# A fused vision encoder on one core: the class token's 128 equal rows as an expert tile of their own

**Profiler page.** How to read it: one execution, slowest core, us unless ns; L and a number is a source line. 1 busy time by engine, 2 the same in 40 slices (tenths; PEclk the granted TensorE clock), 3 DMA queues, 4 the chain that set the end, 5 groups by cost and what they waited for, 6 DMA issues and landing times.

```text
span 484.5 us, 6610 instructions
## 1 busy us (share of the span) xinstructions
PE 418.6 (86%) x2005; PEld 305.3 (63%) x2005; DVE 280.0 (58%) x641; ACT 153.6 (32%) x407; POOL 186.3 (38%) x305
## 2 busy tenths in 40 slices
...
## 3 DMA queue, kind: packets, MB, share of 16 engines
...
## 4 chain that ended last, share of the span: by engine, by line
PE 68%; DVE 7%; DMA 6%; POOL 6%; SPq 6%; issue 3%; ACT 2%; POOLq 0%; ACTq 0%; DVEq 0%
PE pKV L782 16%; PE pConv L852 13%; PE pM L782 11%; PE pM L1095 7%; PE pXm L838 3%; PE pT L795 2%; DMA sorted_rows<-pay,sloti 2%; PE pHT L788 2%; DMA bc_aq<-in_L_ffn_act_scale 2%; DMA arena<-in_L_ffn_W 2%; PE pXm L1083 2%; PE pHT L1083 2%; PE pConv L1083 2%; PE pXl L1083 2%; PE pT L788 2%
## 5 line engine op out<-in xcount | busy, mean ns | idle before, releaser
L852 PE MATMUL pConv<-cwT,xTm 128*128 128x256 f32 x288 | 76.4, 393 | 0.8 <-ACT pe_sb L510 0.8
L782 PE MATMUL pKV<-la_wkv,xhT 128*128 128x512 f32 x144 | 67.8, 593 | 0.3 <-ACT pay L558 0.3
L852 PEld LDWEIGHTS pConv<-cwT,xTm 128*128 128x128 f32 x288 | 53.5, 198 | 15.4 <-issue 10.0
L1095 PE MATMUL pM<-arena,kv 128*128 128x256 f32 x208 | 47.1, 379 | 0.0
...
L1095 PEld LDWEIGHTS pM<-arena,kv 128*128 128x128 f32 x208 | 38.5, 190 | 4.7
L516 ACT ACTIVATE xhT<-pHT,vecT 128x128 f32<-128x128 f32 x72 | 29.1, 457 | 33.5 <-PE pKV L782 31.4
L681 POOL TENSOR_TENSOR red_sum<-red_sum,pe_sb 128x256 f32<-128x256 f32 x32 | 26.2, 818 | 33.4 <-ACT pe_sb L510 33.4
L782 PEld LDWEIGHTS pKV<-la_wkv,xhT 128*128 128x128 f32 x144 | 25.6, 190 | 19.9 <-issue 19.2
L1193 DVE BATCH_NORM_STATS2 bnp<-pe_sb 128x6 f32<-128x256 f32 x36 | 15.2, 421 | 37.4 <-ACT pe_sb L510 37.0
L670 POOL COPY xp<-arena 128x588 f32<-128x588 f32 x36 | 25.7, 719 | 28.3 <-PE pXl L838 23.5
L625 ACT ACTIVATE kv<-pXl,kv 128x128 f32<-128x128 f32 x26 | 8.1, 364 | 86.0 <-PE pXl L1083 86.0
...
## 6 DMA issues: line engine op xcount, KB each, us to landing
...
w_qkv<-in_L_attn_W_qkv SPq DMA_DIRECT2D x1, 768.0 KB, 10.4
...
```

What stands on the lines that cost most here:

```text
L782: ins = pe.matmul(dst, lhs(k), w[:, k, n0:n1], start=(k == 0), stop=(k == KC - 1))
L852: ins = pe.matmul(pConv[:, 0:C], l, cwT[0:k, c, :], start=(c == 0), stop=(c == NCH - 1))
L1095: ins = pe.matmul(yb[b][:, 0:C], hT[:, c, :], w2b[b][:, c, :], start=(c == 0), stop=(c == FC - 1))
```

**Timings so far.**

| | kernel before |
|---|---|
| median of 3 runs | 488.81 us |
| the profiled execution, its time | 486.63 us |
| its span in the profile | 484.5 us |
| TensorE busy | 418.6 us, 86% |
| VectorE / GpSimd / ScalarE busy | 280.0 / 186.3 / 153.6 us |
| mean granted TensorE clock | 0.932 |
| TensorE busy in 60 to 240 us | about 99% |
| TensorE busy in 300 to 320, 320 to 340, 340 to 360 us | 12.53, 15.70, 4.14 us |
| DMA share in 402 to 474 us, where the tiles run | 0.94 to 1.07, 317 to 372 GB/s |
| TensorE busy in the same | 12.0 of each 12 us, but the first |

**Task.**

```python
h = concatenate([broadcast_to(cls_tok, (128, 1, 256)), tok(x)], axis=1)   # 128 x 6 x 256
h = h + attn0(layernorm(h))        # causal: token 0 sees itself alone
h = h + ternary_ffn(layernorm(h))
h = h + attn1(layernorm(h))        # a recurrence over the tokens
h = h + experts(layernorm(h))

def experts(x):
    keys = einsum('btd,d->bt', x, wr) + br
    e = mod(floor(keys), 8)
    # row by row: relu(x @ W1[e] + b1[e]) @ W2[e] + b2[e], W1 is 8 x 256 x 1024, W2 is 8 x 1024 x 256
```

**Patch.** The class token (t = 0) leaves the routing. Its key is floored alone (`K0`) as soon as its row is there, one expert index is read from it, and that expert's weights are loaded into the buffer of tile 0 while the patches are still being worked on. Four new kinds of steps, `E0` (turn the rows), `E1` (hidden layer), `E2` (output) and `E3` (residual), run inside the ordered lists. The other 640 rows need NT = (640 - 8) // 128 + 8 = 12 tiles and five scatters. SyncE's first transfers come in another order, and all four lists are laid out anew.

```diff
-NT = (P * S - E) // P + E
+T0 = 1
+NS = S - T0
+NT = (P * NS - E) // P + E
+NPAIR = (NT - 3) // 2
+NLAST = range(2 + 2 * NPAIR, NT)
...
 ORDER = {                      # "pe", before and after, the first steps
-XT.0 P1.0 XT.1 CA.0 CB.0 XT.2 CA.1 CB.1 XT.3 Z3.0 CA.2 XT.4 CB.2 HT.0 S1.0 CA.3 CB.3 XT.5 HT.1 CA.4 KV.0 CB.4 Z5.0 CA.5 Z4.0 CB.5 XT.6 P2.0 C1.0 KV.1
+XT.0 P1.0 CA.0 XT.1 CB.0 XT.2 CA.1 CB.1 XT.3 Z3.0 XT.4 CA.2 HT.0 CB.2 KV.0 XT.5 CA.3 HT.1 CB.3 KV.1 CA.4 XT.6 CB.4 HT.2 S1.0 P2.0 Z4.0 XT.7 CA.5 HT.3
...
+CB.32 KV.28 W5.2 XT.35 CA.33 CB.33 W6.2 HT.29 CA.34 E0.0 CB.34 W7.2 S1.3 HT.30 CA.35 KV.29 S2a.3 S2b.3 KV.30 HT.31 CB.35 S3.2 KV.31 HT.32 E1.0 S4.2
+KV.32 W1.3 S3.3 W2.3 S4.3 HT.33 E1.1 S5.2 E1.2 KV.33 HT.34 E1.3 S6.2 KV.34 HT.35 E2.0 S5.3 E2.1 S6.3 KV.35 E2.2 S7.2 E2.3 S7.3 S8d.2 S8a.2 S8b.2 S8c.2
...
@@ SyncE, the first transfers
+            sp.dma_start(la_wkv[:, :, :], wsrc("L0_tok_la_wkv")).then_inc(s["wkv_in"], 16)
             load_strip(1)
             for t, n, name in first_weights[0:1]:
-                sp.dma_start(t, wsrc(n)).then_inc(wt_in[name], 16)
-            sp.dma_start(la_wkv[:, :, :], wsrc("L0_tok_la_wkv")).then_inc(s["wkv_in"], 16)
-            for t, n, name in first_weights[1:6]:
                 sp.dma_start(t, wsrc(n)).then_inc(wt_in[name], 16)
             load_strip(2)
...
+            sp.dma_start(tw_raw.bitcast(I32), ap["L0_ffn_ternary_weight"].rearrange("(k p) n -> p k n", p=P)).then_inc(s["tern_in"], 16)
+            for t, n, name in first_weights[6:] + first_weights[1:6]:
+                sp.dma_start(t, wsrc(n)).then_inc(wt_in[name], 16)
             for n, src, w in bc_names:
                 sp.dma_start(bc[n][:, :], everywhere(ap[src])).then_inc(s["bcs_in"], 16)
-            sp.dma_start(tw_raw.bitcast(I32), ap["L0_ffn_ternary_weight"].rearrange("(k p) n -> p k n", p=P)).then_inc(s["tern_in"], 16)
-            for t, n, name in first_weights[6:]:
-                sp.dma_start(t, wsrc(n)).then_inc(wt_in[name], 16)
...
@@ SyncE, ahead of the tiles
-            for load in (load_w1, load_b1, load_w2, load_b2):
-                load(0, 0)
+            sp.wait_ge(s["key0_ready"], 1)
+            e0 = sp.value_load(expert0[0:1, 0:1], min_val=0, max_val=E - 1)
+            sp.dma_start(w1b[0], ap["L1_ffn_W1"][bass.ds(e0, 1)].rearrange("e (k p) n -> p (e k) n", p=P)).then_inc(s["w0_in"], 16)
+            sp.dma_start(b1s[0], vecT[:, bass.ds(e0 * FC + NVEC, FC)]).then_inc(s["w0_in"], 16)
+            sp.dma_start(w2b[0], ap["L1_ffn_W2"][bass.ds(e0, 1)].rearrange("e (c p) n -> p (e c) n", p=P)).then_inc(s["w0_in"], 16)
+            sp.dma_start(rest[1][:, 0:C], ap["L1_ffn_b2"][bass.ds(e0, 1)].partition_broadcast(P).rearrange("p e n -> p (e n)")).then_inc(s["w0_in"], 16)
+            sp.wait_ge(s["hid0_done"], 4)
+            load_w1(0, 0)
...
+            sp.wait_ge(s["y0_ready"], 1)
+            sp.dma_start(out.rearrange("b s c -> s b c")[0], ysb[0]).then_inc(s["cls_out"], 16)
             sp.wait_ge(s["tiles_ready"], 1)
...
@@ TensorE
+                elif kind == "E1":
+                    if i == 0:
+                        pe.wait_ge(s["w0_in"], 64)
+                        pe.wait_ge(s["x0_ready"], 1)
+                        pe.wait_ge(s["pe_ready"], NPATCH)
+                    if i >= 2:
+                        pe.wait_ge(s["hid0_ready"], i - 1)
+                    for c in (2 * i, 2 * i + 1):
+                        for k in range(KC):
+                            ins = pe.matmul((pXl if i % 2 else pConv)[:, (c % 2) * P:(c % 2 + 1) * P], w1b[0][:, k, c * P:(c + 1) * P],
+                                            xsT[0][:, k * P:(k + 1) * P], start=(k == 0), stop=(k == KC - 1))
+                    ins.then_inc(s["hid0_done"], 1)
+                elif kind == "E2":
+                    pe.wait_ge(s["hid0_ready"], 4)
+                    for c in (2 * i, 2 * i + 1):
+                        ins = pe.matmul(pConv[:, 0:C], hT[:, c, :], w2b[0][:, c, :], start=(c == 0), stop=(c == FC - 1))
...
@@ VectorE
+                elif kind == "K0":
+                    key_floor(slice(0, 1))
+                    v.tensor_scalar(expert0[:, :], keyi[:, 0:1], E - 1, None, ALU.bitwise_and).then_inc(s["key0_ready"], 1)
...
@@ GpSimd
-            for t in range(S):
+            for t in range(NS):
                 g.indirect_dma_start(sorted_rows, bass.IndirectOffsetOnAxis(sloti[:, t:t + 1].bitcast(U32), 0),
-                                     pay[:, t, :], None, bounds_check=NT * P - 1, oob_is_err=False).then_inc(s["scattered"], 16)
+                                     pay[:, T0 + t, :], None, bounds_check=NT * P - 1, oob_is_err=False).then_inc(s["scattered"], 16)
```

More of the change, by code:

```diff
@@ L76 @@
 L_EXP = 2 * P
-L_TILE = L_EXP + S * E
+L_TILE = L_EXP + NS * E
 L_WIDTH = L_TILE + NT * E
@@ L88 @@
     "act": """
[L89 to L96, removed]
@@ L97 @@
-S10.3 X0.0 X1.0 S1.5 S3.4 S3.5 S7.4 S8a.4 S8d.4 S8c.4 S7.5 S8b.4 S8a.5 S9a.4 S9b.4 S8d.5 S9b.5 S8b.5 S8c.5 S9a.5 S10.4 S10.5
+XE.0 P1.0 XE.1 CE.0 XE.2 CE.1 XE.3 HE.0 CE.2 XE.4 KE.0 HE.1 CE.3 XE.5 KE.1 XE.6 CE.4 HE.2 S1.0 P2.0 XE.7 CE.5 HE.3 KE.2 XE.8 CE.6 KE.3 HE.4 CE.7 XE.9
+KE.4 HE.5 CE.8 XE.10 KE.5 HE.6 CE.9 W1.0 XE.11 HE.7 KE.6 XE.12 W2.0 CE.10 KE.7 HE.8 CE.11 XE.13 KE.8 XE.14 HE.9 CE.12 C1.0 KE.9 L3.0 HE.10 CE.13 XE.15
+HE.11 KE.10 CE.14 XE.16 HE.12 KE.11 W3.0 XE.17 CE.15 S3.0 KE.12 XE.18 W5.0 CE.16 HE.13 XE.19 CE.17 W7.0 C2.0 CE.18 XE.20 S1.1 HE.14 KE.13 W1.1 XE.21
@@ new lines @@
+W2.1 CE.19 S7.0 HE.15 KE.14 S8a.0 CE.20 XE.22 HE.16 KE.15 XE.23 CE.21 HE.17 KE.16 XE.24 CE.22 HE.18 KE.17 XE.25 CE.23 L3.1 HE.19 KE.18 XE.26 CE.24
+HE.20 KE.19 CE.25 HE.21 KE.20 S8c.0 S8d.0 S3.1 W3.1 S9a.0 S9b.0 KE.21 HE.22 CE.26 S8b.0 HE.23 KE.22 XE.27 W5.1 KE.23 XE.28 S7.1 HE.24 S8a.1 W7.1 W1.2
+S8c.1 S8d.1 W2.2 S9b.1 S9a.1 S8b.1 KE.24 HE.25 S10.0 XE.29 CE.27 KE.25 HE.26 KE.26 CE.28 S10.1 HE.27 XE.30 L3.2 KE.27 S1.2 CE.29 XE.31 CE.30 XE.32
+W3.2 CE.31 XE.33 HE.28 XE.34 CE.32 KE.28 W5.2 CE.33 XE.35 HE.29 E0.0 CE.34 W7.2 S1.3 HE.30 KE.29 KE.30 HE.31 CE.35 S3.2 KE.31 HE.32 E1.0 KE.32 W1.3
@@ L98 @@
+S3.3 W2.3 HE.33 E1.1 E1.2 KE.33 HE.34 E1.3 KE.34 HE.35 KE.35 S7.2 S7.3 L3.3 S8a.2 S8b.2 S8d.2 S9b.2 S8b.3 S8a.3 S8c.2 S8d.3 S9b.3 S8c.3 S9a.2 S9a.3
+W3.3 W5.3 W7.3 S10.2 X0.0 S10.3 X1.0 S1.4 S1.5 S3.4 S3.5 S7.4 S8a.4 S8d.4 S8c.4 S7.5 S8b.4 S8a.5 S9a.4 S9b.4 S8d.5 S9b.5 S8c.5 S8b.5 S9a.5 S10.4 S10.5
 """,
     "pool": """
-T2.0 CP.0 CP.1 CP.2 RA.0 CP.3 RS.0 CP.4 RA.1 CP.5 RS.1 S1b.0 RA.2 RS.2 S1a.0 RA.3 T1.0 C1.0 RS.3 C2.0 RA.4 RS.4 CP.6 CP.7 RA.5 CP.8 RS.5 CP.9 RA.6
-CP.10 RS.6 RA.7 RS.7 CP.11 RA.8 RM.0 RS.8 W0.0 CP.12 W2.0 RA.9 RS.9 RA.10 RS.10 CP.13 CP.14 RA.11 CP.15 RS.11 RA.12 RS.12 CP.16 RA.13 RS.13 CP.17
@@ L102 @@
[L102 to L105, removed]
@@ L106 @@
-S11.2 G2.3 S1a.4 S1b.4 S11.3 S1a.5 S1b.5 S4a.4 S4b.4 S4b.5 S4a.5 S6.4 S6.5 G3a.4 G3b.4 G3b.5 G3a.5 G2.4 G2.5 S11.4 S11.5
+T2.0 CP.0 CP.1 CP.2 RA.0 CP.3 RS.0 CP.4 RA.1 CP.5 RS.1 CP.6 RA.2 S1b.0 RS.2 CP.7 T1.0 RA.3 RS.3 CP.8 RA.4 RS.4 CP.9 RA.5 S1a.0 RS.5 CP.10 C1.0 C2.0
+RA.6 RS.6 CP.11 RA.7 RS.7 CP.12 RA.8 RM.0 RS.8 W0.0 CP.13 W2.0 RA.9 RS.9 CP.14 RA.10 RS.10 CP.15 RA.11 RS.11 CP.16 CP.17 RA.12 RS.12 RA.13 CP.18 RA.14
+RS.13 CP.19 RS.14 RA.15 CP.20 W4.0 RS.15 CP.21 S4b.0 RA.16 RS.16 S4a.0 RA.17 CP.22 RM.1 RS.17 W0.1 S1a.1 RA.18 S1b.1 W2.1 RS.18 S6.0 CP.23 RA.19 CP.24
@@ new lines @@
+RS.19 RA.20 CP.25 RS.20 RA.21 RS.21 CP.26 RA.22 RS.22 CP.27 RA.23 RS.23 CP.28 RA.24 RA.25 RS.24 RS.25 G3b.0 S4a.1 S4b.1 RS.26 W4.1 RA.26 RM.2 CP.29
+W0.2 S6.1 W2.2 CP.30 G2.0 CP.31 S1b.2 G3b.1 RA.27 RS.27 G2.1 S11.0 S1a.2 RA.28 CP.32 RS.28 S11.1 RA.29 CP.33 RA.30 CP.34 CP.35 RS.29 RS.30 RA.31 W4.2
+RS.31 RA.32 RS.32 RA.33 S1a.3 RS.33 S1b.3 RA.34 E3.0 RS.34 RA.35 RM.3 W0.3 W2.3 RS.35 S4a.2 S4b.2 S4a.3 S4b.3 S6.2 S6.3 G3b.2 G3b.3 W4.3 G2.2 G2.3
+S11.2 S1b.4 S1a.4 S11.3 S1b.5 S1a.5 S4b.4 S4a.4 S4a.5 S4b.5 S6.4 S6.5 G3a.4 G3b.4 G3b.5 G3a.5 G2.4 G2.5 S11.4 S11.5
@@ L107 @@
 """,
     "pe": """
-XT.0 P1.0 XT.1 CA.0 CB.0 XT.2 CA.1 CB.1 XT.3 Z3.0 CA.2 XT.4 CB.2 HT.0 S1.0 CA.3 CB.3 XT.5 HT.1 CA.4 KV.0 CB.4 Z5.0 CA.5 Z4.0 CB.5 XT.6 P2.0 C1.0 KV.1
-CA.6 XT.7 CB.6 XT.8 C2.0 CA.7 HT.2 CB.7 HT.3 KV.2 CA.8 XT.9 CB.8 KV.3 HT.4 CA.9 XT.10 CB.9 W1.0 KV.4 HT.5 CA.10 W2.0 HT.6 CB.10 KV.5 XT.11 S2b.0 HT.7
-S2a.0 KV.6 CA.11 XT.12 HT.8 CB.11 KV.7 XT.13 CA.12 HT.9 CB.12 KV.8 XT.14 CA.13 HT.10 CB.13 KV.9 XT.15 CA.14 HT.11 CB.14 KV.10 CA.15 XT.16 HT.12 CB.15
-KV.11 CA.16 XT.17 W3.0 CB.16 XT.18 W4.0 HT.13 CA.17 XT.19 KV.12 CB.17 W5.0 KV.13 XT.20 HT.14 S3.0 W7.0 CA.18 W6.0 CB.18 HT.15 KV.14 CA.19 XT.21 CB.19
@@ new lines @@
+CB.5 KV.2 XT.8 CA.6 HT.4 CB.6 KV.3 CA.7 XT.9 CB.7 HT.5 KV.4 CA.8 XT.10 CB.8 KV.5 HT.6 CA.9 XT.11 CB.9 W1.0 KV.6 HT.7 CA.10 XT.12 HT.8 CB.10 W2.0 S2a.0
+KV.7 CA.11 XT.13 CB.11 KV.8 CA.12 XT.14 CB.12 HT.9 S2b.0 C1.0 XT.15 KV.9 CA.13 HT.10 CB.13 HT.11 KV.10 XT.16 CA.14 HT.12 CB.14 KV.11 CA.15 XT.17 W3.0
```

(119 more changed lines are left out.)

39 lines of the change are left out of this document (24 added, 15 removed).

**Effect.** Run time went down by 3.5%.

The changed kernel took 469.25 us (468.75 to 469.99, 4 runs) beside 488.81 us for the kernel before, whose four runs reach from 482.19 to 489.77 us. The ratio on record, taken from the single runs, is 0.9645, 95% interval 0.9549 to 0.9741; the medians divided give 0.960. A second measurement gave 472.44 us beside 487.10 us, 0.9677 (0.9622 to 0.9733).

What follows compares the result with a forecast made beforehand. The prediction took TensorE to set the pace in the tiles and to be full among the late patches. It summed -7.2 - 1.3 + 5.5 + 0.5 - 2.5 = -5.0 us to 483.5 us, range 479 to 487.5 us.

Steps and rivals of the forecast that it cites:

- E1: Not a run: the step for the hidden layer of the class token's expert, where the forecast feared TensorE would wait.
- this term: Start of the kernel: putting the class token's turn behind patch 2 and the third strip earlier gains 2.5 us.
- a wait of 3.3 us of TensorE in front of the class token's turn: At the start, TensorE waited 3.3 us for VectorE's work on w_qkv; the new order was to gain 2.5 us there.
- the changed arrivals: Start of the kernel: something is lost to the new arrival order of transfers, leaving a gain of 2.5 us.
- One tile fewer: Tile stage, where TensorE sets the pace: one tile of 13 goes, -7.2 us, all on the path.
- One scatter fewer: Scatters 1.27 us apart: with five, tile 2's weights, held behind the last landing, start earlier, -1.3 us.
- The class token's expert gives back 5.5 us: Among the last patches, where TensorE is full: of about 7 us, 5.5 us delay the patches' end, 1.5 us fill gaps.
- The tile part as a whole: Tile and scatter removed, expert and key's floor added: -7.2, -1.3, +5.5 and +0.5 us.
- the key's floor: On VectorE: some eight tiny operations are added, costing say +0.5 us.
- The way to a slower end: In-order lists: late expert weights or key make TensorE wait before E1; 6 us gives about 490 us; slower 0.06.
- Right sign: Whole kernel: forecast -5.0 us, with a chance of 0.90 for faster.

**Why the prediction was wrong.**

**The main cause of the gain is the new layout of the four lists together with the order of the first transfers: it alone, with 13 tiles and all six tokens routed, brought 477.48 us beside 488.11 us.** The forecast gave this term 2.5 us; it measured 10.6 us. In the changed kernel, with 12 tiles, the same two parts are worth 12 to 15 us (484.64 us with the old lists and transfers, 469.25 and 472.44 us with the new).

- *The step that failed: a wait of 3.3 us of TensorE in front of the class token's turn was taken for what the start had to give.* The same kernel had a chain of waits whose first 45 us went elsewhere: SyncE's issues, then the landing of the last of twelve broadcast constants at 36.4 us, then GpSimd, whose list held the copy of patch 6 behind its wait for them, then TensorE at 44.84 us, where TensorE itself had only 0.55 us to wait. The profile page of the kernel before even listed that transfer among the lines of its chain. With VectorE's item moved so that the 3.3 us wait vanished, and nothing else, the kernel took 489.11 us beside 487.10 us, as TensorE then stood 6.9 us in front of patch 6 in its trace. The new layout takes away the wait itself: the ternary weight is sent far earlier, ahead of the constants, and GpSimd meets its wait for the constants after the copy of patch 9. TensorE is busy for 51.65 us of the first 60 in place of 48.09 us.
- *The transfers' order was held for a detail* (the forecast took something off for "the changed arrivals"). With only that order put back in the changed kernel, it took 478.96 us where the changed kernel took 469.25 and 472.44 us; in its trace TensorE waited 5.0 us for the ternary weight, and the last product with la_wkv, the end of the patches, came 7.1 us later. With the old lists too it took 484.64 us, so the lists carry another 5.7 us.
- *A wait costs clock as well, which the forecast left out.* In the kernel before, the granted clock was 0.71 in the 5 us behind the 3.3 us wait, and eight records of the convolution's products took 3.59 us where eight took 1.97 us at 1.00:

```profile
17.51 1.97 PE L852 MATMUL pConv<-cwT,xTm 128*128 128x256 f32 x8
29.55 3.59 PE L852 MATMUL pConv<-cwT,xTm 128*128 128x256 f32 x8
```

  Behind this wait that cost lay off the chain, as the wait did: with both gone, nothing was gained. In the changed kernel the clock stays at 1.00 up to 260 us. The Trainium skill, "TensorE: Matmul & The Clock Gate", section "What's actually happening", says that activity is what releases the throttle; by that rule, the traces agree: with the item moved, the clock was 0.50 in 45 to 50 us, at the end of the wait of 6.9 us, which is close to the lower of the two levels, 1.2 of 2.4 GHz.
- *One tile fewer, -7.2 us: right.* From tile to tile it is 7.24 to 7.25 us before and after, but for the first and last ones. *One scatter fewer, -1.3 us: right within the spread of the traces.* From the first scatter to tile 3, five traces with five scatters took 33.5 us in the mean and three with six 34.7 us; two traces of the changed kernel alone differ by 2.7 us there.
- *The class token's expert gives back 5.5 us: too much for the new layout.* Its 24 products start between 228.0 and 249.5 us, among the last patches. With each cut to next to nothing the scatter started 1.3 to 3.0 us earlier and the time was 470.21 us, between the two measured times of the changed kernel. The reading that TensorE is full there, so that most of the added work is added time, was taken from the old layout. With the new one and no expert, TensorE was busy for only 24.93 of the 30 us at 220 to 250 us (28.21 us in the kernel before), so there were some 5 us of gaps for the 7 us of work. Behind the patches the chain goes on through VectorE's scores and sums for tokens 2 to 5, and TensorE waits 11.8 us at one place for one of them. In the old layout the same work cost some 3 us ahead of the scatter, by one pair of traces.
- *The tile part as a whole* was forecast at -2.5 us (7.2 and 1.3 less, 5.5 and 0.5 more). In the old lists, with the new steps put in by hand, it brought 3.5 us; in the new lists 5.0 us by the medians (472.44 against 477.48 us, measured at different times) and 7.3 to 8.3 us by the spans of the traces. What the key's floor costs (0.5 us in the forecast) was not measured by itself.
- *The way to a slower end* that was named, the expert's weights or key coming late, did not occur: TensorE shows no wait for that expert's weights.
- *Right sign, wrong reasons for the size:* the forecast undersized the start by 8 us and oversized the expert's cost by 2.5 to 4.2 us, and both errors go the same way.

What stays open: what the new order of transfers gives with the old lists, which of the four lists carry the rest, why the layout's gain ahead of the scatter (8.0 us in its trace) is larger than the 3.6 us more that TensorE is busy in the first 60 us, and how much of the before kernel's spread comes from the constants' landing. Their first reader started at 36.40 us in its trace, and at 38.6 and 38.7 us in two kernels with the same first transfers. The kernels whose start hangs on it spread over 5.6 to 8.1 us in 10 to 13 runs (the kernel before over 7.6 us in a set of 4), those with the new transfers over 1.2 to 2.7 us in 4 runs. The changed kernel with the old transfers, whose start hangs on the ternary weight sent behind the constants, spread over just 2.5 us in 4 runs; so no run isolates it.
